# The first chunk of a state-space scan, prepared beside the quantisation of the feed-forward weights

**Trace summary.** How to read it: one execution, slowest core, us unless ns; L and a number is a source line. 1 busy time by engine, 2 the same in 40 slices (tenths; PEclk the granted TensorE clock), 3 DMA queues, 4 the chain that set the end, 5 groups by cost and what they waited for, 6 DMA issues and landing times.

```text
span 5479.0 us, 80228 instructions
## 1 busy us (share of the span) xinstructions
PE 4926.0 (90%) x22532; PEld 3285.3 (60%) x22532; DVE 4669.8 (85%) x5783; ACT 2794.1 (51%) x4599; POOL 3956.6 (72%) x2042
## 2 busy tenths in 40 slices
PE   1699999999999779999989989989998998999967
PEld 1588888888888345555555555555555555555544
DVE  6666666676766189999999999999999999999997
ACT  1111111111111267677677677767766767677754
POOL 4333333333333099999999999999999999999996
PEclk9999999999999889999999999999999999999989
DMA  2011111111111222333233323233333333332221
GB/s 79 30 42 40 42 42 42 42 42 42 42 40 37 78 88 89 97 94 107 92 96 93 109 86 98 94 96 107 92 95 100 94 96 94 103 101 85 93 86 63
DMA packets 292070, 423.43 MB, mean 77 GB/s; under 512 B 33872, under 2 KB 123984, under 8 KB 287584
## 3 DMA queue, kind: packets, MB, share of 16 engines
q1 hardware_dynamic: 291680, 419.02, 24.6%
HBM read 348.62 MB, written 70.29 MB: 76 GB/s over the span
## 4 chain that ended last, share of the span: by engine, by line
DVE 18%; issue 15%; PE 15%; ACT 8%; POOL 8%; DVEq 1%; DMA 0%; POOLq 0%; ACTq 0%; SPq 0%
DVE hs L1150 12%; DVE acc L1164 6%; POOL v L958 5%; PE mm L1212 3%; ACT decay L1116 3%; PE ht L1278 3%; PE mm L1221 3%; PE mm L1266 2%; POOL hw L968 2%; PE mm L1250 1%; PE yw L1288 1%; DVEq L818 1%; PE mm L1229 1%; ACT L1041 1%; ACT L1125 1%
## 5 line engine op out<-in xcount | busy, mean ns | idle before, releaser
L958 POOL TENSOR_TENSOR v<-u,b_rep 128x1024 f32<-128x1024 f32 x1024 | 2401.5, 2363 | 99.7 <-DVE hs L1150 96.1
L1116 ACT ACTIVATE decay<-dt,a_neg 128x512 f32<-128x512 f32 x2048 | 1393.7, 688 | 832.9 <-DVE hs L1150 804.4
L1278 PEld LDWEIGHTS ht<-ident,hs 128*128 128x128 f32 x6400 | 776.8, 144 | 1113.4 <-issue 659.9
L1150 DVE TENSOR_TENSOR_SCAN hs<-decay,v 128x512 f32<-128x512 f32 x1024 | 1223.3, 1212 | 159.6 <-POOL v L958 116.7
L1150 DVE TENSOR_TENSOR_SCAN hs<-decay,carry,v 128x512 f32<-128x512 f32 x1024 | 1284.4, 1272 | 27.3 <-ACT decay L1116 14.7
L1278 PE MATMUL ht<-ident,hs 128*128 128x128 f32 x6400 | 1009.4, 282 | 246.6 <-DVE acc L1164 107.4
L1164 DVE SCALAR_TENSOR_TENSOR acc<-ht,c_now,acc 128x512 f32<-128x512 f32 x1600 | 1164.0, 728 | 8.0 <-PE ht L1278 7.5
L490 ACT ACTIVATE sg<-gate 128x512 f32<-128x512 f32 (+1 forms) x192 | 108.1, 563 | 1333.3 <-PE up L536 1333.3
L968 POOL TENSOR_TENSOR hw<-hs,c_rep 128x512 f32<-128x512 f32 x448 | 572.2, 1277 | 10.4 <-DVE hs L1150 10.4
L1212 PE MATMUL mm<-x_in,w_in 128*128 128x512 f32 x1024 | 519.4, 616 | 20.9 <-DMA x_in<-xnt_d 17.3
L1266 PE MATMUL mm<-w_out,yt 128*128 128x512 f32 x1024 | 506.4, 600 | 9.3 <-ACT xb L1026 5.7
(11 more groups left out here) (127 smaller groups left out, 7914.9 us busy)
## 6 DMA issues: line engine op xcount, KB each, us to landing
b_rep<-ssm_d SPq DMA_DIRECT2D x512, 256.0 KB, 3.5
tap_diag<-tap_d SPq DMA_DIRECT2D x128, 256.0 KB, 3.6
w_out<-in_L_attn_W_out SPq DMA_DIRECT2D x32, 1024.0 KB, 7.0
rtb<-res_d SPq DMA_DIRECT2D x128, 256.0 KB, 4.2
c_rep<-ssm_d SPq DMA_DIRECT2D x448, 64.0 KB, 3.3
xt<-in_L_attn_x SPq DMA_DIRECT2D x64, 256.0 KB, 2.8
xnt_d<-xntb SPq DMA_DIRECT2D x64, 256.0 KB, 2.7
rt<-in_L_attn_x SPq DMA_DIRECT2D x64, 256.0 KB, 2.6
```

The source lines that it names most:

```text
L958: nc.gpsimd.tensor_tensor(v[k % 2][:, j:j + 2, :], u[g][:, j:j + 2, :], b_rep[k % 4][:, :].unsqueeze(1).broadcast_to([P, 2, CL]), ALU.mult ...
L1116: nc.scalar.activation(decay[n % 3][:, :], dt[g][:, j, :], ACT.Exp, scale=a_neg[:, GD * g + j, s:s + 1]).then_inc(decay_ready, 1)
L1150: nc.vector.tensor_tensor_scan(h[k % 2][:, j, :], decay[n % 3][:, :], v[k % 2][:, j, :], carry[:, s, GD * g + j:GD * g + j + 1] if c.secon ...
L1278: last = nc.tensor.transpose(ht[add_no[k, t] % 2][:, j, :], h[k % 2][:, j, t * P:(t + 1) * P], ident[:, :])
```

**Old kernel.**

| | before |
|---|---|
| median of 3 runs | 5480.2 us (5480.04 to 5481.34) |
| the profiled execution | 5480.81 us, span 5479.0 us |
| PE / DVE / ACT / POOL busy in the span | 90% / 85% / 51% / 72% |
| span until `phase_a` issues its first load | 177.9 us |
| span from the last feed-forward matmul (1819.5 us) to the first product v of the scan (1936.1 us) | 116.6 us |
| mean granted TensorE clock | 0.979 of full speed |

**Reference program.**

```python
xn = layernorm(x)
# state-space branch: D_INNER 1024, 16 states, convolution over 4 tokens
x_branch, z = split(xn @ W_in, 2)
xc  = silu(causal_depthwise_conv(x_branch, conv_w) + conv_b)
B_par, C_par, dt0 = split(xc @ W_x)              # 16, 16 and 1 columns
dt  = softplus(dt0 + dt_bias);  A = -exp(A_log)
h_t = h_{t-1} * exp(dt_t * A) + (dt_t * xc_t) * B_t;   y_t = h_t . C_t
attn = ((y + xc * D_param) * silu(z)) @ W_out
# feed-forward branch: fp4(.) rounds blocks of 16 to the E2M1 grid
ffn  = (silu(fp4(xn) @ fp4(w_gate).T) * (fp4(xn) @ fp4(w_up).T))
ffn  = fp4(ffn) @ fp4(w_down).T
out  = x + attn + ffn
```

**Modification.**

`phase_w` now also computes chunk 0's normalisation, its turned x, in-projection, convolution, SiLU and the B, C, dt product, in units of one matmul (or one set of four turns), up to three units behind each group of turned weight blocks. ScalarE copies each task out one group later. xc, the halo and the rows of B, C and dt go to DRAM, and `phase_b` loads them ahead of its first chunk in place of computing them. The diagonals have four buffers rather than two and are built at every second group at first, and then behind the convolutions that use them. A row block of w_down (1408 wide) is now two steps of 768 and 640. In `phase_b` half of the D diagonals are set later, and the loads are put in a new order; the preload of the exponential's table is dropped in the empty chunk. `phase_a` still makes the x of chunk 0, for z.

```diff
--- before.py
+++ after.py
@@ -152,58 +152,160 @@
...
-def phase_w(nc, ctx, w_gate, w_up, w_down, conv_w, gu, wd, ident, tap_d):
+def phase_w(nc, ctx, w_gate, w_up, w_down, conv_w, gu, wd, ident, tap_d, x, W_in, conv_b, W_x, xc_d, halo_d, ssm_d):
...
-    steps = [(w_gate[r * P:(r + 1) * P, :], H, gu, r * P) for r in range(NI)]
-    steps += [(w_up[r * P:(r + 1) * P, :], H, gu, I + r * P) for r in range(NI)]
-    steps += [(w_down[r * P:(r + 1) * P, :], I, wd, r * P) for r in range(NH)]
+    steps = [(w_gate[r * P:(r + 1) * P, :], H, gu, r * P, 0) for r in range(NI)]
+    steps += [(w_up[r * P:(r + 1) * P, :], H, gu, I + r * P, 0) for r in range(NI)]
+    steps += [(w_down[r * P:(r + 1) * P, a:b], b - a, wd, r * P, a // P)
+              for r in range(NH) for a, b in ((0, CUT), (CUT, I))]
     groups = [(s, b, min(4, st[1] // P - b)) for s, st in enumerate(steps) for b in range(0, st[1] // P, 4)]
-    last_group = {s: g for g, (s, _, _) in enumerate(groups)}
+    last_group = {s: g for g, (s, _, _, ) in enumerate(groups)}
...
+    order = [("turn", 0), ("turn", 1), ("turn", 2), ("turn", 3), ("ip", 0)]
+    for i in range(ND):
+        order += [("ip", i + 1)] if i + 1 < ND else []
+        order += [("cv", i)] + ([("ssm", i - 1)] if i else [])
+    order += [("ssm", ND - 1)]
+    UNITS = {"turn": 1, "ip": KH, "cv": KC, "ssm": 1}
+    units = [(what, i, k) for what, i in order for k in range(UNITS[what])]
+
+    def needs(what, i):
+
+        if what == "turn":
+            return []
+        if what == "ip":
+            return [("turn", NT - 1)] if i < 2 else [("ip", i - 2)]
+        if what == "cv":
+            return [("ip", i)] + ([("cv", i - 1)] if i else [])
+        return [("cv", i)]
+
+    early, made_at = {}, {}
+    for g in range(5, len(groups)):
+        early[g] = []
+        room = 3 if groups[g][0] < 2 * NI else 2
+        while units and len(early[g]) < room and all(made_at.get(task, g) < g for task in needs(*units[0][:2])):
+            what, i, k = units.pop(0)
+            early[g].append((what, i, k))
+            if k == UNITS[what] - 1:
+                made_at[what, i] = g
+    assert not units
+    ended = {g: [task for task, at in made_at.items() if at == g] for g in range(len(groups))}
+    diag_at = {}
+    for i in range(ND):
+        diag_at[2 * i if i < 4 else made_at["cv", i - 4] + 2] = i
     block = ctx.enter_context(nc.Block())
...
     @block.sync
     def _(sp):
-        for s, (src, width, _, _) in enumerate(steps):
+        def store_diag(i):
+            sp.wait_ge(diag_set, KC * (i + 1))
+            sp.dma_start(tap_d[i], diag[i % 4][:, :, :]).then_inc(diag_stored[i % 4], 16)
+
+        def load_ip(i):
+            if i >= 2:
+                sp.wait_ge(ip_done, i - 1)
+            sp.dma_start(w_ip[i % 2][:, :, :],
+                         W_in.rearrange("(k p) n -> p k n", p=P)[:, :, i * P:(i + 1) * P]).then_inc(ip_loaded[i % 2], 16)
+
+        def store_xc(i):
+            sp.wait_ge(xc_ready, i + 1)
+            sp.dma_start(xc_d[:, i, :], xc[i % 4][:, :]).then_inc(xc_stored[i % 4], 16)
+
+        def store_ends():
+            sp.wait_ge(ip_copied, ND)
+            sp.dma_start(halo_d, halo[:, :, :]).then_inc(ends_stored, 16)
+            sp.wait_ge(ssm_copied, 1)
+            for to, a, b in ((NS, 0, NS), (0, NS, 2 * NS), (2 * NS, 2 * NS, NR)):
+                sp.dma_start(ssm_d[0, to:to + b - a, :], ssm_sb[a:b, :]).then_inc(ends_stored, 16)
+
+        for s, (src, width, _, _, _) in enumerate(steps):
             if s >= 3:
                 sp.wait_ge(normed, s - 2)
             sp.dma_start(raw[s % 3][:, 0:width], src).then_inc(loaded[s % 3], 16)
             if s == 2:
+                sp.dma_start(xt[:, :, :], x[0:CL, :].rearrange("(t p) h -> p t h", p=P)).then_inc(xt_loaded, 16)
                 sp.dma_start(taps[:, :, :], conv_w.rearrange("(k p) o n -> p k (o n)", p=P),
                              allow_slow_non_contiguous=True).then_inc(taps_loaded, 16)
-            if s >= 8 and s - 8 < ND:
-                i = s - 8
-                sp.wait_ge(diag_set, KC * (i + 1))
-                sp.dma_start(tap_d[i], diag[i % 2][:, :, :]).then_inc(diag_stored[i % 2], 16)
-        for p in range(2):
-            sp.wait_ge(diag_stored[p], 16 * (ND // 2))
+                for dest, part in ((bias[:, :], conv_b.rearrange("(k p) -> p k", p=P)),
+                                   (w_x[:, :, :], W_x.rearrange("(k p) n -> p k n", p=P))):
+                    sp.dma_start(dest, part, allow_slow_non_contiguous=True).then_inc(small_loaded, 16)
+                for i in range(2):
+                    load_ip(i)
+            for g, i in diag_at.items():
+                if groups[g][0] + 6 == s:
+                    store_diag(i)
+            for i in range(2, ND):
+                if groups[made_at["ip", i - 2]][0] + 5 == s:
+                    load_ip(i)
+            for i in range(ND):
+                if groups[made_at["cv", i]][0] + 7 == s:
+                    store_xc(i)
+        for i in range(2, ND):
+            if groups[made_at["ip", i - 2]][0] + 5 >= len(steps):
+                load_ip(i)
+        for i in range(ND):
+            if groups[made_at["cv", i]][0] + 7 >= len(steps):
+                store_xc(i)
+        store_ends()
+        for p in range(4):
+            sp.wait_ge(diag_stored[p], 16 * (ND // 4))
+            sp.wait_ge(xc_stored[p], 16 * (ND // 4))
+        sp.wait_ge(ends_stored, 64)
...
@@ -219,14 +321,39 @@
                 if s >= 3:
                     pool.wait_ge(w_turned, last_group[s - 3] + 1)
                 quant.scale_back(nc.gpsimd, wq[(s - 1) % 2][:, 0:width], width, Step.number(s - 1))
+            if s == 3:
+                pool.wait_ge(half_set, 1)
+                pool.wait_ge(ln_vec, 3)
+                nc.gpsimd.tensor_tensor(rstd[:, 1, :], rstd[:, 0, :], half[:, :], ALU.pow).then_inc(rstd_ready, 1)
...
     @block.vector
     def _(dve):
+        nc.vector.memset(half[:, :], -0.5).then_inc(half_set, 1)
+
+        def first_norms():
+            dve.wait_ge(xt_loaded, 16)
+            for i in range(NT):
+                last = nc.vector.bn_stats(stats[:, i, :], xt[:, i, :])
+            last.then_inc(ln_vec, 1)
+            dve.wait_ge(ln_vec, 1)
+            nc.vector.memset(scrap[:, :], 0.0)
+            for i in range(NT):
+                last = nc.vector.bn_aggr(mv[:, i, :], stats[:, i, :])
+            last.then_inc(ln_vec, 1)
+            dve.wait_ge(ln_vec, 2)
+            nc.vector.tensor_scalar(rstd[:, 0, :], mv[:, :, 1], EPS, None, ALU.add).then_inc(ln_vec, 1)
+
+        def first_xn():
+            dve.wait_ge(rstd_ready, 1)
+            for i in range(NT):
+                nc.vector.tensor_scalar(xt[:, i, :], xt[:, i, :], mv[:, i, 0:1], rstd[:, 1, i:i + 1],
+                                        ALU.subtract, ALU.mult).then_inc(ln_vec, 1)
+
         g = 0
         for s in range(len(steps) + 2):
             if s < len(steps):
@@ -244,24 +371,91 @@
                 dve.wait_ge(w_hi, g + 1)
                 nc.vector.tensor_tensor(lo, src, hi.bitcast(F32), ALU.subtract).then_inc(w_lo, 1)
                 g += 1
+            if s == 3:
+                first_norms()
+            if s == 4:
+                first_xn()
...
     @block.scalar
     def _(act):
...
+
         for g in range(len(groups)):
             src, (hi, _) = parts(g)
             act.wait_ge(w_turned, g + 1)
             nc.scalar.activation(hi, src, ACT.Copy).then_inc(w_hi, 1)
-            if g < ND:
-                if g == 0:
+            if g in diag_at:
+                i = diag_at[g]
+                if i == 0:
                     act.wait_ge(taps_loaded, 16)
-                if g >= 2:
-                    act.wait_ge(diag_stored[g % 2], 16 * (g // 2))
+                if i >= 4:
+                    act.wait_ge(diag_stored[i % 4], 16 * (i // 4))
+                    act.wait_ge(cv_done, i - 3)
                 for k in range(KC):
-                    nc.scalar.activation(diag[g % 2][:, k, :], ident[:, :], ACT.Copy,
-                                         scale=taps[:, g, k:k + 1]).then_inc(diag_set, 1)
+                    nc.scalar.activation(diag[i % 4][:, k, :], ident[:, :], ACT.Copy,
+                                         scale=taps[:, i, k:k + 1]).then_inc(diag_set, 1)
+            for task in ended.get(g - 1, ()):
+                copy_out(*task)
+        for task in ended[len(groups) - 1]:
+            copy_out(*task)
...
     @block.tensor
     def _(pe):
+        def early_unit(what, i, k):
+            first, last = k == 0, k == UNITS[what] - 1
+            if what == "turn":
+                pe.wait_ge(ln_vec, 4 + i)
+                for j in range(KH):
+                    made, done = nc.tensor.transpose(xturn[i][:, j * P:(j + 1) * P], xt[:, i, j * P:(j + 1) * P],
+                                                     ident[:, :]), x0_turned
+            elif what == "ip":
+                if first:
```

(175 more changed lines are left out.)

**Forecast.** It took the engines' waits at two seams, the weight stage (paced by VectorE) and the scan stage's opening, as what the change acts on. Terms: -23 - 81 + 1 = -103 us, so 5377 us, range 5355 to 5398.

**After the run.** Faster: a run takes 1.8% less time than it did.

The kernel after takes 5381.0 us (median of 4 runs, 5380.57 to 5382.24), against 5480.8 us before: a ratio of 0.9819, 95% interval 0.9804 to 0.9833. That is 99.8 us less; the prediction had 103 us less.

A forecast was written before the change was run, and what follows sets the result against it.

The forecast's parts named there:

- The opening of the scan stage: Scan stage's opening: dt_rep lands near 1831, C's copy near 1837, v near 1855, so -81 us.
- The diagonals: Weight stage: four buffers and wider spacing end VectorE's wait behind ScalarE, taking 34 of 37.5 us.
- The split of w_down: Weight stage: fixed costs of the halved w_down passes, which a shorter last pass about pays back.
- The early work in the weight stage: Weight stage: about 6 us of VectorE operations for first norms, plus 5 us for loads and late copies.
- The norms: VectorE in the weight stage: some eight operations at 0.68 us each, about 6 us.
- The term for loads and late copies: Weight stage: 5 us more for loads and late copies.
- TensorE's early products: Weight stage: 16 take 9.4 us, so 72 take about 42 us of TensorE time, in gaps it has anyway.
- The way to lose: Weight stage: transposed weights held back in all 38 groups, some 130 us more against about 115 gained, about 5495 us.

**Why the prediction was right, and which of its steps were not.**

The change made the kernel 99.8 us faster (5480.8 to 5381.0 us, ratio 0.9819, interval 0.9804 to 0.9833). The main cause is that the scan stage no longer computes its first chunk alone before it can scan: the stretch from the last feed-forward matmul to the first product v fell from 116.6 to 37.7 us, which is 78.9 us. With only the diagonals changed this stretch stayed at 114.9 us. A further 22.1 us came from the weight stage, where a wait of 34 us went and 12 us of new work came. The stages between and behind changed by 0.8 and 1.1 us, within what equal code showed from run to run.

- **The opening of the scan stage: 81 us were forecast, 78.9 measured.** The step was to keep the chain that ends at v (18.4 us) and to move only its start forward, to the copy of C. It held: from C's copy to v it is 17.8 us before and after. The copy of C was put 14 us behind the stage's first load; it came 16.6 us behind it, as the 66 KB load for C's turn came into use 7.8 us after its issue, behind 1 MB of xc and three B rows. With that one load moved ahead of them it took 5.0 us, and the opening fell by a further 5.6 us, to 32.1 us (5375.5 us in all). So what is left there is bound by the order of loads as well as by the softplus chain. The Trainium skill (page "DMA: Bandwidth & Descriptors", section "Queues, rings and completion order") says that each DMA engine consumes the descriptors of a ring in order; the two times, 7.8 and 5.0 us, agree.
- **The diagonals: 34 us were forecast, 33.9 measured, with some luck.** ScalarE, in its program order, waited 49.6 us for stores of diagonals ahead of the copies that VectorE needs. With nothing changed but four buffers, every second group and the stores to match, the weight stage fell from 177.9 to 144.1 us (5445.9 us in all). The forecast took 34 of VectorE's 37.5 us of waiting and gave no reason for the difference. What made it is VectorE's first masking pass over a block (L116): it takes longer when GpSimd multiplies beside it, and without the waits it does so more often. 22 of these passes took 18.9 us before and 23.1 us without the waits.
- **The split of w_down: forecast to pay for itself, measured at 1.3 us** (144.1 to 145.4 us). Equal code differed by 1.1 us in this stage from one run to the next, so a cost is not clearly shown.
- **The early work in the weight stage: 11 us forecast, 10.5 measured** (145.4 to 155.9 us), but as a sum of other parts, so that the agreement is in part luck. The norms take 5.7 us of VectorE, as forecast at 6. The term for loads and late copies was 5 us and came to 8.0: a raw block 2.3 us late, as its load was issued behind 5.9 us of issuing W_x; a copy 1.8 us late; 2.1 us more of waiting for the copies of w_down's blocks; and 1.8 us more until the stores of the early results are in. Some 2.8 us come back, which the forecast did not have: that masking pass meets GpSimd's multiplication less often (20.7 us for 22, against 23.5 us with the diagonals and the split alone). Together that is 10.9 us, against 10.5 measured.
- **TensorE's early products: the step that was mis-sized.** The forecast took 16 records of the trace for 16 products and so 42 us for the 72. An FP32 product stands there as two records (64 for the 32 of the early in-projection), so those 9.4 us were eight products. They also ran at a mean granted clock of 0.75, behind 17.3 us in which TensorE did nothing; at a granted clock of 1.00 eight records of the same line took 3.6 us. In the kernel after the early work keeps TensorE busy for 68 us, some 65 of them in the 72 products. The conclusion stood all the same, as the gaps were wider than either figure: with the early work in, TensorE still waits 31 us for GpSimd's quantised blocks from 30 us on. The records of such a product begin 0.43 us apart, so 0.86 us for 512 columns, against 0.23 us for the feed-forward stage's FP32R products. The Trainium skill (page "FP8 and Floating Point Precision", section "TensorE Precision Notes") states four passes through the array for true FP32; the measured 3.7 times is near that.
- **The way to lose, early work that holds up every group of weights by 3 to 4 us, did not come about.** VectorE's waits for ScalarE's copies in the weight stage come to 6.2 us in all, against 2.3 us without early work.

**What to carry to other kernels.**

Where a stage opens with work that no engine can overlap, look for an earlier stage in which those engines wait, and price the move there by the engine that sets its pace (here VectorE, 10.5 us), not by the work moved (68 us of TensorE). A wait on a store in an engine's program order can hold another engine through a copy that comes behind it (here 49.6 us of ScalarE's waits and 37.5 us of VectorE's); the first engine's row names the store, the second's only the first engine. After such a move the order of loads decides part of the opening: the small load that the first instruction in order waits for goes first (5.6 us here). And before a row of matmuls is used as a price, count how many records one product has, and look at the clock granted in that row.

**What had not been expected of the hardware.**

A VectorE pass over 128x512 (L116) takes 0.42 us alone and 1.10 us where GpSimd's multiplication runs beside it. Two of them in the kernel after, with that multiplication above the second:

```profile
29.01 0.41 DVE L116 TENSOR_SCALAR w_m<-w_t 128x512 int32<-128x512 int32 x1
...
36.51 1.05 POOL L151 TENSOR_TENSOR w_q<-w_t,w_small 128x512 f32<-128x512 f32 x1
36.74 1.10 DVE L116 TENSOR_SCALAR w_m<-w_t 128x512 int32<-128x512 int32 x1
```

Before the change the six passes that came late, behind ScalarE's waits, took 0.41 or 0.42 us each; with only the diagonals changed the same passes took 1.10 or 1.11 us each. So taking the waits away made VectorE busier: 134.6 us in a stage of 144.1 us, against 131.0 us in 177.9 us. That GpSimd is the cause is read from which passes are slow; no run moved its multiplication by itself.
